# Expert changes with every low part made on VectorE, attention samples in class order, and the last stage's first tile prepared inside the attention drain

### What does this kernel compute?

```python
x = _L0_cond_ref(x, expert_idx, Wi, bi, Wo, bo, gamma, beta)     # 8 experts, one per sample
# h = gelu(x @ Wi[e] + bi[e]); o = h @ Wo[e] + bo[e]; layer norm of o + x, times gamma[e] plus beta[e]
x = _L1_cond_ref(x, mask, timestep, attention_bias, ...)         # 16 heads, bias and mask per sample
# embedding of the timestep -> scale, shift; layer norm; attention; feed-forward of width 1024
x = _L2_cond_ref(x, safety_score, U, V, ...)                     # Gram-Schmidt of U and V, gated response
x = _L3_cond_ref(x, condition, ...)                              # 3 classes of feed-forward, one per sample
```

### What does the change do?

In the expert stage Wi is cast in three pieces (a quarter, a quarter, a half), Wo in two as before; VectorE makes the low parts of all five, and GpSimd none. VectorE's tile now makes the residual sum first, then the splits of the first two parts of the hidden rows, and only then the layer statistics. The stores of the embedding and of the last expert tile go out on ScalarE's queue; the load of the embedding rows of the first quad is shared by both queues. Two groups of small vector operations (late_rows, late_out_rows) move behind the first attention step. The attention stage takes its samples in class order: a new table of bytes, made in the setup, gives for each rank the slot to read, the slot to write and the sample's number, so bias, mask and embedding are fetched sample by sample. Before its last two steps SyncE waits only for the stores of the quads up to the third last, and loads the first three tiles of the last stage; TensorE turns the first of them, and VectorE splits it, before their last drain step. The mask of a quad comes in four transfers of one sample each, not two of two samples. The safety scores come in as one column and are spread and ordered by a matmul.

```diff
@@ -88,6 +88,8 @@
 OUT_BIAS = ("L3_cond_b2_nr", "L3_cond_b2_tsr", "L3_cond_b3_sr")
+PARTS_I = 3
+CUTS_I = (0, FF // 4, FF // 2, FF)
 HALF_TURN = float(np.nextafter(np.float32(np.pi), np.float32(0)))
...
@@ -362,12 +369,13 @@
-            staged = stage[:, n // 2, :].rearrange("p (k n) -> p k n", k=(KC, FC)[n // 2])
-            if n < 2:
-                v = (slice(None), slice(None), slice(n * FF // 2, (n + 1) * FF // 2))
+            which = n // PARTS_I
+            staged = stage[:, which, :].rearrange("p (k n) -> p k n", k=(KC, FC)[which])
+            if n < PARTS_I:
+                v = (slice(None), slice(None), slice(CUTS_I[n], CUTS_I[n + 1]))
             else:
-                v = (slice(None), slice((n - 2) * FC // 2, (n - 1) * FC // 2))
-            hi, lo = (wi, wo)[n // 2]
+                v = (slice(None), slice((n - PARTS_I) * FC // 2, (n - PARTS_I + 1) * FC // 2))
+            hi, lo = (wi, wo)[which]
             return hi[v], lo[v], staged[v]
...
@@ -475,10 +489,10 @@
                 sp.dma_start(piece, inp["wb"][:, bass.ds(n * PIECE, PIECE)]).then_inc(s["b_w_in"], 16)
-                sp.wait_ge(s["mask_in"], g * 32)
-                for b2 in range(2):
-                    sp.dma_start(mask8[b2 * S:(b2 + 1) * S, bass.ds(n * PAIRS, PAIRS), :],
-                                 inp["mask_Bx1xSxS_bk0"][bass.ds(n * QS, QS)].rearrange("(a b) o q k -> b q (a o) k", b=2)[b2])\
+                sp.wait_ge(s["mask_in"], g * (16 * QS))
+                for j, b in enumerate(ranked(sp, 2, n)):
+                    sp.dma_start(mask8[(j % 2) * S:(j % 2 + 1) * S, bass.ds(n * PAIRS + j // 2, 1), :],
+                                 inp["mask_Bx1xSxS_bk0"][bass.ds(b, 1)].rearrange("a o q k -> q (a o) k"))\
                         .then_inc(s["mask_in"], 16)
...
@@ -502,29 +516,25 @@
             with sp.Fori(0, E - 1) as e:
-                sp.wait_ge(s["a_w_lo"], e * 2 + 2)
+                sp.wait_ge(s["a_w_lo"], e * PARTS_I + PARTS_I)
                 sp.wait_ge(s["a_w_last"], e * 2 + 2)
...
             n_a = total(sp, 0)
-            sp.wait_ge(s["emb_done"], 1)
-            sp.dma_start(emb_dram, emb).then_inc(s["emb_out"], 16)
-            a_store(n_a)
...
-            first = slots(sp, slot_i, 0, 0, A_SLOTS - 1, 2)
+            first = ranked(sp, 0, 0)[0:2]
             sp.wait_ge(s["a_out"], apart(sp, (n_a + 1) * 16))
             sp.wait_ge(s["a_x_in"], apart(sp, (n_a + 2) * (16 * QS)))
-            load_quad(sp, [n + QS for n in first], l0_out, s["b_x_in"])
+            load_quad(sp, first, l0_out, s["b_x_in"])
             sp.wait_ge(s["emb_out"], 16)
+            load_ada(sp, ranked(sp, 2, 0)[0:2])
             sp.wait_ge(s["b_w_in"], apart(sp, (n_a + 1) * 16))
...
                     sp.wait_ge(s["b_norm"], i)
-                load_quad(sp, [n + QS for n in src], l0_out, s["b_x_in"])
+                load_quad(sp, src, l0_out, s["b_x_in"])
...
@@ -543,17 +553,18 @@
                 if among(i, 1) and (not isinstance(i, int) or i >= 0):
+                    of = ranked(sp, 2, i + 1)
                     sp.wait_ge(s["b_added"], 2 * i + 2)
-                    load_bias(sp, i + 1)
+                    load_bias(sp, of)
                 if among(i, 2):
-                    src = slots(sp, slot_i, 0, (i + 2) * QS, A_SLOTS - 1)
+                    src = ranked(sp, 0, i + 2)
                     b_load_x(i + 2, src)
...
                 if among(i, -3):
-                    dst = slots(sp, slot_i, 1, (i - 3) * QS, C_SLOTS - 1)
+                    dst = ranked(sp, 1, i - 3)
                     b_store(i - 3, dst)
...
@@ -563,11 +574,19 @@
                 b_step(i)
-            for i in range(NQ - 2, NQ + 3):
+            for i in range(NQ - 2, NQ + 1):
                 b_step(i)
...
-            sp.wait_ge(s["b_out"], NQ * (16 * QS))
+            sp.wait_ge(s["b_pv"], 2 * NQ)
+            sp.wait_ge(s["b_out"], (NQ - 3) * (16 * QS))
+            for g in range(LEAD):
+                if g:
+                    sp.wait_ge(s["c_x_in"], g * 16)
+                sp.dma_start(x_ring[:, g, :].rearrange("p (a d) -> p a d", a=PAIRS),
+                             l2_out[g * QS:(g + 1) * QS].rearrange("(a b) s d -> (b s) a d", b=2))\
+                    .then_inc(s["c_x_in"], 16)
+            b_step(NQ + 1)
+            b_step(NQ + 2)
...
@@ -675,8 +691,8 @@
                     for f in range(FC):
-                        if f % (FC // 2) == 0:
-                            pe.wait_ge(s["a_w_lo"], 2 * e + f // (FC // 2) + 1)
+                        if f * P in CUTS_I:
+                            pe.wait_ge(s["a_w_lo"], PARTS_I * e + CUTS_I.index(f * P) + 1)
                         last = hidden(ps[:, 1 + f // 2, (f % 2) * TQ:(f % 2 + 1) * TQ], wi, xs, f)
...
@@ -916,22 +932,24 @@
             pe.wait_ge(s["emb_done"], 1)
-            pe.wait_ge(s["resp_ready"], 3)
             b_step(-1)
...
                 b_step(i)
+            pe.wait_ge(s["resp_ready"], 3)
             with pe.Fori(3, NQ - 1) as i:
                 b_step(i)
-            for i in range(NQ - 1, NQ + 3):
-                b_step(i)
...
-            pe.wait_ge(s["c_w_lo"], NQ)
...
+            for i in range(NQ - 1, NQ + 2):
+                b_step(i)
+            c_turn(0)
+            b_step(NQ + 2)
...
+            pe.wait_ge(s["c_w_lo"], NQ)
...
@@ -997,14 +1014,14 @@
             def cast_weight(e, n, first):
-                act.wait_ge(s["a_w_in" if n < 2 else "a_wo_in"], e * 16 + 16)
-                if n == 2 and first is not None:
+                act.wait_ge(s["a_w_in" if n < PARTS_I else "a_wo_in"], e * 16 + 16)
+                if n == PARTS_I and first is not None:
                     act.wait_ge(s["a_fc2"], first)
                 hi, _, staged = w_piece(n)
-                act.activation(hi, staged, ACT.Copy).then_inc(s["a_w_hi" if n < 2 else "a_w_mid"], 1)
...
-            cast_weight(0, 0, None)
-            cast_weight(0, 1, None)
+                act.activation(hi, staged, ACT.Copy).then_inc(s["a_w_hi" if n < PARTS_I else "a_w_mid"], 1)
...
+            for n in range(PARTS_I):
+                cast_weight(0, n, None)
             act.wait_ge(s["setup_ps"], 1)
...
@@ -1060,29 +1079,34 @@
                 a_tiles(e)
-                cast_weight(e + 1, 0, None)
-                cast_weight(e + 1, 1, None)
+                for n in range(PARTS_I):
+                    cast_weight(e + 1, n, None)
                 act.wait_ge(s["const_in"], 16)
                 g0, _ = bounds(act, 0, e + 1)
-                cast_weight(e + 1, 2, g0)
-                cast_weight(e + 1, 3, g0)
+                cast_weight(e + 1, PARTS_I, g0)
+                cast_weight(e + 1, PARTS_I + 1, g0)
             a_tiles(E - 1)
...
             act.activation(wrap, wrap, ACT.Sin).then_inc(s["setup_act"], 1)
-            act.wait_ge(s["setup_act"], 2)
+            act.wait_ge(s["setup_act"], 3)
             act.activation(wrap, wrap, ACT.Silu).then_inc(s["setup_act"], 1)
...
-            first = slots(act, slot_i, 0, 2, A_SLOTS - 1, 2)
+            act.wait_ge(s["emb_done"], 1)
+            act.dma_start(emb_dram, emb).then_inc(s["emb_out"], 16)
+            act.wait_ge(s["a_y"], n_a + 1)
+            act.dma_start(l0_out[bass.ds(nc.s_assert_within(n_a, 0, A_TILES, skip_runtime_bounds_check_because="the number of tiles") * QS, QS)].rearrange("(a b) s d -> (b s) a d", b=2), yout[:, :, :])\
+                .then_inc(s["a_out"], 16)
...
+            first, ofa = ranked(act, 0, 0)[2:QS], ranked(act, 2, 0)
             act.wait_ge(s["a_out"], (n_a + 1) * 16)
             act.wait_ge(s["a_x_in"], n_a * (16 * QS) + 2 * (16 * QS))
-            load_quad(act, [n + QS for n in first], l0_out, s["b_x_in"], 2)
+            load_quad(act, first, l0_out, s["b_x_in"], 2)
             act.wait_ge(s["emb_out"], 16)
-            load_ada(act, 0)
-            act.wait_ge(s["a_w_lo"], 2 * E)
-            load_bias(act, 0)
+            load_ada(act, ofa[2:QS], 2)
+            act.wait_ge(s["a_w_lo"], PARTS_I * E)
+            load_bias(act, ofa)
...
@@ -1262,9 +1286,10 @@
+            c_xhi(0)
             act.activation(warm[:, 1:2], k("freq"), ACT.Gelu)
             act.sem_inc(s["c_gelu"], 1)
-            c_xhi(0)
+            act.wait_ge(s["b_out"], (LEAD + 1) * (16 * QS))
             for c in range(len(FIRST)):
...
@@ -1297,8 +1322,12 @@
                 hi, lo, staged = w_piece(n)
-                dve.wait_ge(s["a_w_hi"], 2 * e + n + 1)
-                low(lo, staged, hi).then_inc(s["a_w_lo"], 1)
+                if n < PARTS_I:
+                    dve.wait_ge(s["a_w_hi"], PARTS_I * e + n + 1)
+                    low(lo, staged, hi).then_inc(s["a_w_lo"], 1)
+                else:
+                    dve.wait_ge(s["a_w_mid"], 2 * e + n - PARTS_I + 1)
+                    low(lo, staged, hi).then_inc(s["a_w_last"], 1)
...
@@ -1441,7 +1483,10 @@
             def a_tile(g):
-                finish("a", g, xb[:, :, :], 1e-12)
+                dve.wait_ge(s["a_xb"], g)
```

(120 more changed lines are left out.)

1 line of the change is left out of this document (removed).

### What did one profiled run look like?

The page is one execution under the profiler, slowest core; times in us unless marked ns, Lnnn a source line. Parts: engine busy times, 40 slices in busy tenths (PEclk is TensorE's granted clock), DMA queues, the critical chain, the costliest instruction groups (busy, mean ns, idle before and its releaser), DMA issues.

```text
span 1679.9 us, 48104 instructions
## 1 busy us (share of the span) xinstructions
PE 1548.1 (92%) x15353; PEld 1477.7 (88%) x15354; DVE 1213.2 (72%) x2614; ACT 981.4 (58%) x1891; POOL 928.2 (55%) x853
## 2 busy tenths in 40 slices
PE   5999999999986799999999999999999999689995
PEld 4998998898875799999999999999999998688994
DVE  5677777767774778787878787878777777279764
ACT  3555655655542566656665657566666665356663
POOL 6466556646645565656565646465656563057533
PEclk8999999999995999999999999999999999799998
DMA  7232132133125343434352424343434340134322
GB/s 269 89 97 86 58 96 96 46 102 95 43 61 109 61 82 66 88 63 91 59 96 58 97 58 93 63 89 67 85 70 83 72 79 15 26 106 125 94 62 62
DMA packets 241783, 136.74 MB, mean 81 GB/s; under 512 B 158143, under 2 KB 230361, under 8 KB 241241
## 3 DMA queue, kind: packets, MB, share of 16 engines
q1 hardware_dynamic: 226409, 123.17, 31.9%
q10 hardware_dynamic: 15344, 13.20, 2.9%
HBM read 107.21 MB, written 29.10 MB: 81 GB/s over the span
## 4 chain that ended last, share of the span: by engine, by line
PE 74%; DVE 10%; issue 6%; ACT 3%; SPq 1%; POOL 1%; DMA 1%; ACTq 1%; DVEq 1%; POOLq 0%
PE ps L358 21%; PE ps L360 18%; PE ps L359 18%; PE ps L773 5%; PE ps L638 5%; DVE ht_h L1616 3%; PE ps L747 3%; PE ps L761 2%; DVE hid_l L1296 1%; DVE ht_l L1296 1%; ACT ps L1214 1%; PE ps L827 1%; DVE hid_h L1381 1%; PE ps L820 1%; PE ps L693 1%
## 5 line engine op out<-in xcount | busy, mean ns | idle before, releaser
L1296 DVE TENSOR_TENSOR hid_l<-hid,hid_h 128x512 fp32r<-128x512 f32 x264 | 193.0, 734 | 118.4 <-ACT hid_h L1143 82.1
L358 PE MATMUL ps<-wc_hi,hid_h 128*128 128x256 f32 (+1 forms) x680 | 204.0, 300 | 21.8 <-DVE hid_l L1296 21.8
L358 PE MATMUL ps<-xh,wc_hi 128*128 128x256 f32 x720 | 207.5, 288 | 15.3 <-DVE xl L1296 9.1
L1790 POOL TENSOR_TENSOR rstd<-vare,minus_half 128x2 f32<-128x2 f32 x99 | 81.0, 818 | 228.6 <-DVE vare L1398 228.6
L360 PE MATMUL ps<-xh,wc_lo 128*128 128x256 f32 x720 | 204.2, 284 | 0.0
L359 PE MATMUL ps<-xl,wc_hi 128*128 128x256 f32 x720 | 204.2, 284 | 0.0
L359 PE MATMUL ps<-wc_lo,hid_h 128*128 128x256 f32 (+1 forms) x680 | 196.4, 289 | 0.0
L360 PE MATMUL ps<-wc_hi,hid_l 128*128 128x256 f32 (+1 forms) x680 | 196.2, 289 | 0.0
L1043 ACT ACTIVATE hid<-ps,cols 128x256 f32<-128x256 f32 x272 | 114.1, 471 | 136.4 <-PE ps L360 136.4
L1939 POOL TENSOR_TENSOR stage<-stage,amax 128x1024 f32<-128x1024 f32 x64 | 122.1, 1908 | 110.0 <-DVE amax L1578 110.0
L1917 POOL TENSOR_TENSOR stage<-stage,maskf 128x1024 f32<-128x1024 f32 x64 | 165.5, 2606 | 7.0 <-DMA stage<-fside_Bx16xSxS 7.0
(11 more groups left out here) (288 smaller groups left out, 5103.9 us busy)
## 6 DMA issues: line engine op xcount, KB each, us to landing
stage<-fside_Bx16xSxS SPq DMA_DIRECT2D x124, 256.0 KB, 5.0
ada<-emb_dram SPq DMA_DIRECT2D x124, 128.0 KB, 2.8
xin<-x SPq DMA_DIRECT2D x144, 64.0 KB, 2.1
out<-stage SPq DMA_DIRECT2D x144, 64.0 KB, 2.0
l_out<-yout SPq DMA_DIRECT2D x35, 256.0 KB, 2.2
shared<-l_out ACTq DMA_DIRECT2D x34, 256.0 KB, 2.9
l_out<-yout SPq DMA_DIRECT2D x128, 64.0 KB, 2.0
xin<-l_out SPq DMA_DIRECT2D x126, 64.0 KB, 2.1
```

Source lines behind the costliest of these rows:

```text
L358: pe.matmul(o, lhs[0], rhs[0], start=first, stop=False)
L1296: return dve.tensor_tensor(out_t, whole, high.bitcast(F32), ALU.subtract)
L1790: pool.tensor_tensor(to[:, :], of[:, :], minus_half[:, :], ALU.pow).then_inc(sem_rstd, 1)
```

### How fast was the old version?

| what | value |
|---|---|
| median of 3 runs | 1681.51 us (1681.46 to 1684.53) |
| profiled execution: its own time, span | 1681.8 us, 1679.9 us |
| PE, PEld busy | 1548.1 us (92%), 1477.7 us (88%) |
| DVE, ACT, POOL busy | 1213.2 us (72%), 981.4 us (58%), 928.2 us (55%) |
| PE busy, clock, 60 to 480 us (experts) | 398.03 of 420 us, 0.98 |
| PE busy, clock, 446 to 450 us (behind one expert change) | 3.76 of 4 us, 0.57 |
| PE busy, clock, 480 to 510, 510 to 530 us (border to attention) | 19.25 of 30 us at 0.85, 10.02 of 20 us at 0.67 |
| PE busy, clock, 600 to 1400 us (attention) | 788.96 of 800 us, 1.00 |
| PE busy, clock, 1450 to 1470 us (border to the last stage) | 8.50 of 20 us, 0.66 |
| DMA | 136.74 MB, mean 81 GB/s |

### Did it help?

New time over old: 1.0091, so slower.

The changed kernel takes 1696.95 us (median of 4 runs, 1696.08 to 1701.38) against 1681.55 us: a ratio of 1.0091, 95% interval 1.0072 to 1.0109. The profiled execution took 1696.08 us.

What follows compares the result with a forecast made beforehand. The prediction took TensorE, busy 92% of the span, to bound the kernel, with gains only at expert changes and stage borders. It summed 23 + 0 + 11 = 34 us, to 1647 us, range 1636 to 1662 us.

Steps and rivals of the forecast that it cites:

- Expert changes: At the seven expert changes in the expert stage: shorter TensorE waits and a better-kept clock together gain 23 us.
- TensorE's waits for the low parts: At the seven expert changes: about 0.8 us of wait left per change; of 21.9 us some 16 to 18 go.
- The clock: Behind the waits at expert changes: a shorter wait keeps some of 1.7 us lost to clock, 6 us for seven changes.
- the low part of the hidden rows: At an expert change: ready about 443.9 after VectorE's five parts from 435.7 (6.4 us), sum, cast and low part (0.69).
- The cast: Cast of the hidden rows at an expert change: 2.62 us beside GpSimd's low parts before, 0.43 afterwards.
- Border to attention: Where attention begins: stores leave earlier, SyncE's last loads still end near 502 us; 1 us counted, offset by the start.
- Border to the last stage: Between attention and last stage: first tile prepared before the last drain step, its matmuls follow at 1462.5, gaining 11 us.
- The start: At the kernel's start: 1 us lost to the ranks.
- one rival for a slower kernel: Every expert tile: later statistics delay xl, 35 tiles pay 1.1 us each, about 1686 us; slower by over 0.2%: 3%.

### Why was the prediction wrong?

The forecast was 1647 us, 34 us faster than before, in a range of 1636 to 1662, with 3% for slower; the kernel took 1696.95 us against 1681.55. Cut at the same instants, the two traces show 10.5 us gained at the seven expert changes and 9.2 us at the border to the last stage. Against that, 29.6 us were lost in the 19 tiles of the expert stage that lie between the changes, 2.9 us at the start, 0.9 us at the border to attention and 0.7 us in attention.

**The main cause.** SyncE's queue carries, in every expert tile, the store of the finished tile, a piece of a later weight, the masks that attention will need, and only then the four loads of the next tile's rows. The change brings the masks sample by sample: four transfers and a register read of the ranks in place of two transfers, 1.95 us more between the store and the loads (6.57 us for 4.62). Before, that loop ended only about 0.5 us before TensorE needed the rows, so TensorE now waits 27.9 us between 60 and 480 us for loads of x, in 16 waits. With two plain mask transfers and no rank read (the masks then belong to other samples than the rows), and all the rest as changed, the kernel took 1664.18 us, 32.8 us less. With the four transfers and the ranks kept but the loads of x put ahead of them and of the weight piece, it took 1665.23 us. Even these two are faster than the kernel before by 1.0 to 1.1% only, above the forecast's range.

**The second cause, which shares the slack.** The layer statistics come after two splits of the hidden rows, so the normalised rows, and with them the store that heads the queue, come later: ScalarE waits 0.28 us for the shift in a plain tile and 1.75 us behind an expert change, where it did not wait before. With the statistics alone put back the kernel took 1682.31 us, 14.6 us less; with the masks undone too 1662.59 us, only 34.4 us less. Once the masks are short, the times do not show that the late statistics still cost anything.

**Expert changes: 23 us forecast, 10.5 measured.** TensorE's waits for the low parts fell from 21.9 to 7.7 us; the forecast left 0.8 us per change, and 1.1 us were left. With the two mask transfers put back, which takes the waits for x out of these tiles, the seven pairs of tiles gained 18.8 us. There the waits fell by 13.1 us where 16 to 18 were forecast, which is the mis-sized part. The clock did its part: in the kernel before it fell behind six of the seven changes, and the next tile took 15.7 us where it took 14.5 behind the seventh, 7 us in all; with the masks put back it fell behind none. The forecast had 6 us. So the mechanism was right, a fifth too large by itself, and partly eaten by the waits for x.

That the low part of the hidden rows came when it was forecast, 8.1 us behind the start of Wi's low parts where 8.2 were counted, is luck. The five low parts took 5.15 us, not 6.4, and this low part 1.67 us, not 0.69, since GpSimd works on its next sum beside it. The cast did as forecast, 2.62 us before and 0.42 now. The Trainium skill, GPSIMD Engine Reference, section Specifications, says that GpSimd's interfaces to the on-chip memory are shared with VectorE, with contention for VectorE instructions in a two-port mode or with two inputs from that memory. The low part has two such inputs, and its 1.67 us beside GpSimd against 0.69 us without agree; no run here shows in which mode the cast ran.

**Border to attention: nothing forecast, 0.9 us lost.** The stores left earlier (the last tile's 6.0 us after its residual sum where it was 8.3), but the small row operations, moved behind the first attention step, now stand on the chain. VectorE makes them from 541.36 to 546.08 us, and the first sum of scores and bias begins at 546.11, though its matmuls had ended at 545.46. That is 31.78 us after the last residual sum where it was 30.90. No run took these operations back.

**Border to the last stage: 11 us forecast, 9.2 measured.** The first matmul of the last stage began 0.30 us before VectorE began to write the last attention rows, as forecast; in the kernel before it began 11.3 us behind that. What the sum left out is the wait of 3.26 us for the last stores to land, which comes right behind these first matmuls.

**The start: 1 us forecast, 2.9 lost.** The first mask group with its ranks stands ahead of the first reloading of x there too: that began at 39.16 us where it was 36.12, of which 0.7 us came before the queue reached the weight piece. But with the masks put back the start was still 2.6 us longer than before, and with the statistics back as well 1.3 us, so the masks are not all of it; the rest stays open.

**The step that failed.** The forecast did count the two more mask transfers, but only where the border to attention begins. It never asked what they do in the 35 tiles, where the same queue feeds TensorE. The sum has no term for the loads of x, for which the trace before showed no wait between 60 and 480 us; a wait of zero says nothing of how much slack is left. Here 0.5 us was left and 1.95 us were added, and the tiles between the changes took 29.6 us more. The forecast named one rival for a slower kernel: later statistics reaching TensorE through the low part of the next rows (xl), at 1.1 us a tile, to 1686 us. It had one true origin, but not the way it went. The slide reached TensorE through the store and the loads queued behind it, and it was the smaller part.

**What the register read costs.** The gap ahead of the first mask transfer grew from 0.30 to 1.19 us. With the four transfers kept but no ranks read it was 0.29 us again, and the kernel took 1678.38 us, 18.6 us less. The Trainium skill, DMA: Bandwidth & Descriptors, section Latency and other measured facts, gives a `tensor_load` floor of about 600 ns. The load of the ranks took less in this trace, so the measurement decides: its row is 0.27 us, and the first step of the unpacking follows 0.30 us after its start. The unpacking of the four bytes behind it takes about 0.5 us, more than the load.

### What carries over to other kernels?

Before work is added to a queue, follow it to the next consumer and measure the slack there, even if no wait shows: subtract the landing of the last load, counted from the start of its issue, from the time at which it was used. In a queue shared by stores, prefetches for later stages and the next tile's input, put the input first: that alone was worth 31.7 us here, with every transfer kept. Where that put it close behind the weight loads of the next expert, the last load of x took 3.6 to 3.8 us to land instead of 2.1. What two changes to the same loop cost does not add up: undone alone they gave 32.8 and 14.6 us, together 34.4. And a small difference in time can hide a larger one: with four mask transfers in the kernel before, the time rose by 4.0 us, but the plain tiles and the start lost 8.2, and the clock at the expert changes gave 5.4 back.

### What did the runs show of the hardware?

Whether the clock falls behind a wait of 1.7 to 2.9 us differs from one to the next. In the kernel before, TensorE waited 2.39 us at each of the seven expert changes, and the granted clock fell to its lower level (0.50, 1.2 GHz) behind six; with four mask transfers and nothing else changed the waits were the same, and it fell behind one. In the changed kernel it fell behind waits for x of 1.97, 2.68 and 2.72 us, and not behind those of 2.73 and 2.90 us. With masks and statistics both put back it fell behind three of seven waits of 1.65 to 1.76 us. With the masks alone put back, where no wait between 60 and 480 us was above 1.4 us, it never fell. A fall cost some 1.7 us behind the wait of 2.68 us: that tile took 16.91 us, where one without a wait takes 12.50. At a change in the kernel before it cost 1.2 us. The windows around the wait of 2.90 us that ended at 368.00:

```profile
366.00:367.00 1.00, 0.00 (x0) 0.00 (x0) 0.69 (x2) 0.00 (x0) 0.86 (x1) 1.00 0.31 92
...
368.00:370.00 2.00, 2.00 (x17) 2.00 (x18) 0.68 (x1) 0.60 (x1) 1.74 (x3) 1.00 0.01 4
```

The size of a transfer hardly matters for the time that SyncE needs to issue it: four masks of 4 KB took 2.63 us, four loads of x of 64 KB 2.45 us. What a small transfer costs in a full queue is its place. The Trainium skill, DMA: Bandwidth & Descriptors, section Rules for kernel authors, says of spreading transfers over the issuing engines that it only saves sequencer issue time; in this loop, issue time was what TensorE waited for. No run here moved the masks to another queue, so what that would give was not tried.

Where VectorE and GpSimd work at once, the same VectorE instruction took longer: the subtraction of 128x512 1.63 and 1.67 us beside GpSimd, 0.69 us without it.
